# The second layer's beginning and its gates' guarding made inside the first layer's experts, tile by tile

### Which function is being tuned?

```python
x = L0_attn_X
# first layer
mod = (_silu(L0_c) @ L0_wmod).reshape(2, 6, 1, -1)
h = _layernorm(x) * (1 + ca) + sa
x = x + ga * _L0_attn_ref(h, ...)          # causal attention, 16 heads
h = _layernorm(x) * (1 + cb) + sb
x = x + gb * _L0_ffn_ref(h, ...)           # the best of 8 experts, all 8 computed
# second layer
mod = (_silu(L1_c) @ L1_wmod).reshape(2, 6, 1, -1)
ga = (2 * (ga >= 0) - 1) * jnp.maximum(jnp.abs(ga), 0.25)   # gb alike
h = _layernorm(x) * (1 + ca) + sa
rms = jnp.linalg.norm(h, axis=-1, keepdims=True) * 256 ** (-0.5)
xn = h / (rms + 1e-8)
u = _silu(xn @ u_w.T + u_b)
v = _silu(xn @ v_w.T + v_b)
x = x + ga * ((u * toeplitz_mix(v)) @ o_w.T + o_b + h)
h = _layernorm(x) * (1 + cb) + sb
x = x + gb * _L1_ffn_ref(h, ...)           # 2 of 8 experts, routed
```

### What was edited?

The first layer's stage buffers (`qa0`, `ka0`, `va0`) stay allocated through the second layer, and `h`, `xn`, `w_uv` and `w_o1` of the second layer are laid over them. In `top1_experts` all 32 tiles are written out. Behind a tile's own work each engine does one step of a "head": for batch 0 in tiles 6 to 16, for batch 1 in tiles 21 to 31. The gates are guarded in tiles 2 to 5 and 17 to 20, one operation in each, and the scales get their 1 in tiles 0 and 1. `layer1` no longer does these things for j = 0 and 1. In `projections` the order within a chunk is changed on VectorE and ScalarE.

```diff
+                    split(i, 0)
+                    rotate(i, 1, range(1))
                     rest_of_hT(i + 1, 1 - par)
-                    rotate(i, 1, range(1))
-                    split(i, 0)
                     rotate(i, 1, range(1, 2))
...
                 def chunk(i, par):
-                    if not first(i):
-                        split_first(i - 1, 1)
                     if not last_chunk(i):
                         center(i + 1)
                     if not first(i):
+                        split_first(i - 1, 1)
                         split_second(i - 1, 1)
                     if not last_chunk(i):
-                        round_hT(i + 1, 1 - par)
                         take_v(i)
                     split_first(i, 0)
+                    if not last_chunk(i):
+                        round_hT(i + 1, 1 - par)
                     split_second(i, 0)
...
+        minus_mean, squares = m.sb("c_minus_mean", [P, B, TPC]), m.sb("c_squares", [P, 2, D])
+        sign, mag = (m.sb("c_" + n, [P, B, D])[:, :, :] for n in ("sign", "mag"))
...
+        STEPS = ("spread", "power", "mean", "center", "scale", "shift", "square", "mean_square", "root", "invert", "unit")
+        HEAD_FROM = (6, 21)
+        head_at = {HEAD_FROM[j] + n: (j, step) for j in range(B) for n, step in enumerate(STEPS)}
+        MODS_AT, GATES_AT = {0: CA, 1: CB}, {2: GA, 17: GB}
...
         def all_tiles(engine, tile):
 
-            tile(0, 0, 2)
-            tile(1, 1, 2)
-            with engine.Fori(1, NT // 2 - 1) as i:
-                tile(2 * i, 0, 2)
-                tile(2 * i + 1, 1, 2)
-            tile(NT - 2, 0, 1)
-            tile(NT - 1, 1, 0)
+            for t in range(NT):
+                tile(t, t % 2, 2 if t < NT - 2 else NT - 1 - t)
 
         with nc.Block() as block:
             @block.sync
             def _(sp):
+                sp.dma_start(k.w_uv, a["w_uv"].rearrange("(k p) n -> p k n", p=P)).then_inc(k.w_loaded, 16)
+                sp.dma_start(k.w_o1, a["o_wT"].rearrange("(f p) n -> p f n", p=P)).then_inc(k.w_loaded, 16)
+                sp.dma_start(k.bias[:, :], a["b_uv"]).then_inc(k.w_loaded, 16)
+                sp.dma_start(k.toep[:, :, :], a["toep"]).then_inc(k.w_loaded, 16)
                 clear_last_stage(sp)
 
...
                     nc.gpsimd.tensor_tensor(h[:, par, :], h[:, par, :], k.mod1(0, t // JT, SB_), ALU.add).then_inc(h_ready, 1)
 
+                def head(t):
+                    j, step = head_at.get(t, (None, None))
+                    if step == "power":
+                        rows = rows_of_head(j)
+                        pool.wait_ge(head_ve, j + 1)
+                        nc.gpsimd.tensor_tensor(k.rstd[:, rows], k.ve[:, rows], k.neghalf[:, rows], ALU.pow).then_inc(head_rstd, 1)
+                    if step == "root":
+                        pool.wait_ge(k.h_ms, j + 1)
+                        nc.gpsimd.tensor_tensor(k.rms[:, 0, j, :], k.ms[:, 0, j, :], k.half[:, :], ALU.pow).then_inc(k.h_rms, 1)
+
                 def tile(t, par, more):
+                    head(t)
                     if more == 2:
                         scale(t + 2, par)
...
                         act.wait_ge(expert_psum, BANKS * t + e // EPB + 1)
                         nc.scalar.activation(terms[:, e - HALF, :], p_e[:, e // EPB, (e % EPB) * D:(e % EPB + 1) * D],
                                              ACT.Copy, scale=onehot[:, par, e:e + 1]).then_inc(taken_act, 1)
+                    head(t)
+
+                def head(t):
+                    j, step = head_at.get(t, (None, None))
+                    if step == "center":
+                        act.wait_ge(head_mean, j + 1)
+                        for u in range(TPC):
+                            row = j * JT + u
+                            last = nc.scalar.activation(k.h[:, 0, j, u, :], k.x[:, row, :], ACT.Identity,
+                                                        bias=minus_mean[:, j, u:u + 1], scale=k.rstd[:, row:row + 1])
+                        last.then_inc(head_centered, 1)
+                    if step == "square":
+                        act.wait_ge(k.h_ready, j + 1)
+                        for u in range(TPC):
+                            if j or u >= 2:
+                                act.wait_ge(k.h_squared, TPC * j + u - 1)
+                            nc.scalar.activation(squares[:, u % 2, :], k.h[:, 0, j, u, :], ACT.Square,
+                                                 accum_out=k.ss[:, 0, j, u:u + 1]).then_inc(k.h_squared, 1)
+                    if step == "unit":
+                        act.wait_ge(k.inv_ready, j + 1)
+                        for u in range(TPC):
+                            nc.scalar.activation(k.xn[:, j, u, :], k.h[:, 0, j, u, :], ACT.Copy, scale=k.inv[:, j, u:u + 1]
+                                                 ).then_inc(k.xn_ready, 1)
 
...
                     if more:
                         pick(t + 1, 1 - par)
+                    head(t)
+
+                c_head = Count(dve, head_own)
+
+                def head(t):
+                    if t in MODS_AT:
+                        dve.wait_ge(mod_copied, len(halves))
+                        part = k.mods[1][:, :, MODS_AT[t], :]
+                        c_head.step(nc.vector.tensor_scalar(part, part, 1.0, None, ALU.add))
+                    for t0, which in GATES_AT.items():
+                        gate_ = k.mods[1][:, :, which, :]
+                        if t == t0:
+                            c_head.step(nc.vector.tensor_scalar(sign, gate_, 0.0, 2.0, ALU.is_ge, ALU.mult))
+                        if t == t0 + 1:
+                            c_head.step(nc.vector.scalar_tensor_tensor(out=mag, in0=gate_, scalar=-1.0, in1=gate_,
+                                                                       op0=ALU.mult, op1=ALU.max))
+                        if t == t0 + 2:
+                            c_head.step(nc.vector.tensor_scalar(mag, mag, 0.25, None, ALU.max))
+                        if t == t0 + 3:
+                            c_head.step(nc.vector.scalar_tensor_tensor(out=gate_, in0=sign, scalar=-1.0, in1=mag,
+                                                                       op0=ALU.add, op1=ALU.mult))
+                    j, step = head_at.get(t, (None, None))
+                    if j is not None:
+                        rows, hh = rows_of_head(j), k.h[:, 0, j, :, :]
+                    if step == "spread":
+                        dve.wait_ge(k.x2_ready, rows.stop)
+                        aggregate_rows(nc, c_head, k, rows).then_inc(head_ve, 1)
+                    if step == "mean":
+                        dve.wait_ge(head_rstd, j + 1)
+                        nc.vector.scalar_tensor_tensor(out=minus_mean[:, j, :], in0=k.mean[:, rows], scalar=-1.0, in1=k.rstd[:, rows],
+                                                       op0=ALU.mult, op1=ALU.mult).then_inc(head_mean, 1)
+                    if step == "scale":
+                        dve.wait_ge(head_centered, j + 1)
+                        c_head.step(nc.vector.tensor_tensor(hh, hh, k.mod(1, j, CA), ALU.mult))
+                    if step == "shift":
+                        nc.vector.tensor_tensor(hh, hh, k.mod(1, j, SA), ALU.add).then_inc(k.h_ready, 1)
+                    if step == "mean_square":
+                        dve.wait_ge(k.h_squared, TPC * (j + 1))
+                        nc.vector.tensor_scalar(k.ms[:, 0, j, :], k.ss[:, 0, j, :], 1.0 / D, None, ALU.mult).then_inc(k.h_ms, 1)
+                    if step == "invert":
+                        dve.wait_ge(k.h_rms, j + 1)
+                        c_head.step(nc.vector.tensor_scalar(k.rms[:, 0, j, :], k.rms[:, 0, j, :], 1e-8, None, ALU.add))
+                        nc.vector.reciprocal(k.inv[:, j, :], k.rms[:, 0, j, :]).then_inc(k.inv_ready, 1)
 
...
                 all_tiles(dve, tile)
-                dve.wait_ge(mod_copied, len(halves))
-                for which in (CA, CB):
-                    nc.vector.tensor_scalar(k.mods[1][:, :, which, :], k.mods[1][:, :, which, :], 1.0, None, ALU.add).then_inc(mods_ready, 1)
...
                 sp.dma_start(ob_all[:, :], a["o_b"].partition_broadcast(P)).then_inc(small_loaded, 16)
-                sp.dma_start(w[:, :, :], a["w_uv"].rearrange("(k p) n -> p k n", p=P)).then_inc(w_loaded, 16)
-                sp.dma_start(bias[:, :], a["b_uv"]).then_inc(w_loaded, 16)
-                sp.dma_start(toep[:, :, :], a["toep"]).then_inc(w_loaded, 16)
-                sp.dma_start(wo[:, :, :], a["o_wT"].rearrange("(f p) n -> p f n", p=P)).then_inc(w_loaded, 16)
...
                 pool.wait_ge(ve_all, 1)
-                nc.gpsimd.tensor_tensor(k.rstd[:, :], k.ve[:, :], k.neghalf[:, :], ALU.pow).then_inc(rstd_all, 1)
-                nc.gpsimd.memset(half[:, :], 0.5).then_inc(power_set, 1)
-                pool.wait_ge(power_set, 1)
-                for j in range(B):
-                    root_mean_square(j)
```

(104 more changed lines are left out.)

### Where does the old version spend its time?

One profiled execution on the slowest core, in us unless ns is written; L12 is line 12 of the kernel. 1 busy time (PEld: TensorE's weight loads), 2 busy tenths in 40 slices (PEclk: granted clock), 3 DMA queues, 4 the chain that ended last, 5 costly groups with the idle time before them and its releaser, 6 DMA issues. The chain is left out here.

```text
span 2419.7 us, 38970 instructions
## 1 busy us (share of the span) xinstructions
PE 2186.0 (90%) x12976; PEld 1396.1 (58%) x12976; DVE 1670.5 (69%) x2718; ACT 1299.3 (54%) x2506; POOL 878.8 (36%) x1060
## 2 busy tenths in 40 slices
PE   7878999999999999988999599963999999999991
PEld 6752333333333333326777456643888898888891
DVE  7758787878778787815777778874555655555566
ACT  4533777777677777773332344421555555555553
POOL 4552330313121220212555422454345444445351
PEclk9986999999999999999999899985999999999996
DMA  5669025436161611003000100113544434444426
GB/s 199 147 161 124 1 77 110 84 86 115 55 130 57 124 72 46 1 16 121 1 0 0 34 1 1 36 44 125 182 146 142 145 136 140 162 170 142 138 75 222
DMA packets 127399, 227.92 MB, mean 94 GB/s; under 512 B 16689, under 2 KB 91057, under 8 KB 126833
## 3 DMA queue, kind: packets, MB, share of 16 engines
q1 hardware_dynamic: 112672, 180.95, 22.2%
q0 software_dynamic: 14544, 44.61, 11.0%
HBM read 146.65 MB, written 78.48 MB: 93 GB/s over the span
## 5 line engine op out<-in xcount | busy, mean ns | idle before, releaser
L232 DVE TENSOR_REDUCE tile_max<-p_m 128x2 f32<-128x1024 f32 (+1 forms) x628 | 641.9, 1065 | 133.8 <-PE p_m L224 66.7
L1021 ACT ACTIVATE probs<-p_s 128x512 f32<-128x512 f32 (+3 forms) x1280 | 596.4, 534 | 238.5 <-PE p_s L924 233.3
L2302 PE MATMUL p_up<-f_xT,f_w 128*128 128x512 f32 (+1 forms) x2304 | 464.5, 351 | 12.8 <-issue 5.9
L2302 PEld LDWEIGHTS p_up<-f_xT,f_w 128*128 128x128 f32 x2304 | 368.3, 189 | 66.4 <-issue 16.3
L864 POOL TENSOR_SCALAR_AFFINE_SELECT probs<-probs 128x128 f32<-128x128 f32 x512 | 145.3, 293 | 694.0 <-ACT probs L1021 685.2
L221 PE MATMUL p_m<-ka,qa 96*128 96x512 bf16 (+1 forms) x1256 | 352.3, 363 | 12.7 <-DVE tile_max L232 5.0
L924 PE MATMUL p_s<-qa,ka 99*128 99x512 bf16 (+3 forms) x1280 | 351.3, 351 | 13.1 <-ACT probs L1021 7.1
L2471 POOL TENSOR_TENSOR f_w<-f_raw,f_w 128x1024 fp32r<-128x1024 f32 x95 | 231.8, 2450 | 357.1 <-ACT f_w L2357 357.1
L938 PE MATMUL p_o<-probs,va 128*32 128x512 f32 (+3 forms) x2560 | 300.2, 541 | 0.8 <-issue 0.5
L2317 PE MATMUL p_y<-f_w,f_hidden 128*128 128x256 f32 x1872 | 251.1, 280 | 1.0 <-DVE f_hidden L2424 0.6
L221 PEld LDWEIGHTS p_m<-ka,qa 96*128 96x128 bf16 x1256 | 108.3, 99 | 237.7 <-DVE tile_max L232 135.7
(11 more groups left out here) (285 smaller groups left out, 2640.1 us busy)
## 6 DMA issues: line engine op xcount, KB each, us to landing
x_slots<-mods SPq DMA_DIRECT2D x73, 516.0 KB, 4.0
f_raw<-in_W SPq DMA_DIRECT2D x24, 1024.0 KB, 10.9
f_raw<-in_W1a SPq DMA_DIRECT2D x23, 1024.0 KB, 6.0
f_raw<-in_W1b SPq DMA_DIRECT2D x23, 1024.0 KB, 8.3
qk_scr<-parts SPq DMA_DIRECT2D x48, 256.0 KB, 2.8
qa<-qk_scr POOLq DMA_DIRECT2D x42, 256.0 KB, 15.6
ka<-qk_scr POOLq DMA_DIRECT2D x42, 256.0 KB, 17.4
g_ys<-y_rows SPq DMA_DIRECT2D x16, 512.0 KB, 8.8
```

Of the source, the lines that this page charges most:

```text
L232: return nc.vector.tensor_reduce(out=k.tile_max[:, 2 * hp:2 * hp + 2, i, bank], in_=products[:, :, 0:width], op=ALU.max, axis=AX.X)
L1021: nc.scalar.activation(probs[:, (buf * UNITS + n) % NPROBS, h, lo:CH], p_s[:, s_bank(("exp", HG * n + h), buf), lo:CH], ACT.Exp, scale=DH ...
L2302: last = nc.tensor.matmul(p_up[:, f % 2, ab, 0:size], w1[:, wh, ab * KT + kt, f * P:(f + 1) * P], xT[:, t % 2, xh, kt, 0:size], start=(kt, ...
```

### How fast was the old version?

| | |
|---|---|
| time, median of 3 runs | 2427.26 us (2424.31 to 2429.4) |
| the profiled execution | 2421.51 us, span 2419.7 us, mean granted clock 0.949 |
| TensorE (PE) busy | 2186.0 us (90%) |
| VectorE (DVE) busy | 1670.5 us (69%) |
| ScalarE (ACT) busy | 1299.3 us (54%) |
| GpSimd (POOL) busy | 878.8 us (36%) |
| 0 to 175 us (projections), TensorE busy | 140.22 us, granted clock 0.98 |
| 1270 to 1480 us (experts' end, second layer's beginning), TensorE busy | 175.19 us, granted clock 0.92 |
| 1680 to 2380 us (routed experts), TensorE busy | 674.22 us, granted clock 0.99 |

### Did it help?

Change in run time: -0.42%.

| | before | after |
|---|---|---|
| time, median | 2424.91 us (7 runs, 2423.21 to 2429.4) | 2416.28 us (7 runs, 2410.99 to 2418.69) |
| ratio | | 0.9958, 95% interval 0.9946 to 0.9969 |
| profiled execution | 2421.51 us, span 2419.7 us | 2412.45 us, span 2410.7 us |
| attention's first product starts | 176.43 us | 169.90 us |
| the experts' first product (`p_e<-wm`) starts | 1132.62 us | 1125.55 us |

A forecast was written before the change was run, and what follows sets the result against it. It took TensorE's idle wait for `l_xn` to bound the border, with VectorE and TensorE nearly level in the experts. Sum: 2427 - 18 (border) - 1 (clock) + 5 (experts) - 8 (projections) = 2405 us, range 2394 to 2416.

The forecast's parts named there:

- The border: Between the two layers: computing `l_xn` inside the experts takes 18 us off the path, plus 1 us for the clock.
- The projections: In the projections: moving `center` and `split` ahead removes half of TensorE's 2.8 us idle in six chunks, 8 us.
- The loop's turn: In the first layer's experts: writing the tiles out removes the turn of the loop, 15 times 0.35 us, 5 us back.
- The added work: In the experts: heads, gates and scales add about 13 us, perhaps 3 us fit into slack, which leaves 10 us.

### Why the prediction came out where it did

The forecast was 2405 us, a gain of 22 us; the kernel took 2416.28 us, a gain of 8.6 us. The direction was right, and the size was less than half of the forecast, at the slow end of the range. Point by point:

- The border, "18 us off the path, and 1 us for a clock that falls less". Right: from the last product of the experts to the first `p_uv` it was 28.5 us before and 10.1 us after, 18.4 us in all. Centering, squares and scaling of the first two chunks were no longer waited for. In the 6 us from the first `p_uv` on the granted clock was 0.82 in place of 0.70, which by my estimate is worth 0.7 us.
- The projections, "2.8 us idle in a chunk, half of it taken away, 8 us". Nearly right: attention started 6.5 us earlier, and with the old order put back alone it started 7.1 us later again and the kernel took 2425.4 us. The wait before the transpose went altogether; the one before the product fell from 1.56 to 0.86 us. That is more than half of the 2.8 us in a chunk, but later in the stage TensorE waited 2.25 us for `hT`, and a part was given back.
- The loop's turn, "5 us back". The mechanism was right and the size too small: with the tiles written out alone the kernel took 2412.6 us, and the experts 223.5 in place of 232.1 us. (The loop has 14 turns, not the forecast's 15; that is 0.35 us.) What the forecast left out is that the second tile of a turn was slow too, 6.69 us where written-out code takes 6.47.
- The added work, "about 13 us, 3 us of it fit into slack, which leaves 10 us". This is the step that failed. The same work cost 25.7 us in the experts (249.2 against 223.5 us), so they grew by 17 us and not by 5. The length was not far off, 15.5 us of VectorE's busy time by the trace. That a part of it fits into slack and the rest costs its own length was wrong. Taken out in turn, the gates gave back 4.3 us (5.6 us long), then the heads' four large operations 9.7 us (4.9 us long), and the last 11.7 us belong to what is left: VectorE's small operations (5.0 us long) and the heads' steps on ScalarE and GpSimd. These are lengths of single executions; between two kernels that differ in the projections alone the experts' length differed by 2.7 us.

The main cause of the measured outcome is this: a gain of 33.6 us (18.4 at the border, 6.5 in the projections, 8.7 from the loop) was met by 25.7 us that the operations put among the tiles cost. The rest of the change added nothing to what writing out the tiles gives by itself: that alone took 2412.6 us, all of it together 2416.28 us. The prediction took VectorE's busy time for work. Part of it was waiting: the sum of two SBUF operands takes 0.42 us alone and ends some 0.28 us after GpSimd's where GpSimd's came first. While VectorE is on time, its sum into `x` falls into a gap of GpSimd and a tile takes 6.49 us, TensorE's own pace. Made late by about one operation, it comes behind GpSimd's sum of pairs, takes 1.39 us, and the tile takes 7.2 us; the next tile begins as late, so nothing is caught up. The proof is the smallest one: with the tiles written out and a single operation of 1.22 us added behind tile 8, the experts took 14.8 us more and the kernel 18.5 us (2431.2 against 2412.6 us), all 20 tiles behind it at 7.16 to 7.18 us.

The Trainium skill, "SBUF — State Buffer", section "SBUF: two separate sides", says that VectorE and GpSimd share a pair of ports as "an exclusive lock, not a bandwidth split", held for a whole instruction by whichever starts first, where VectorE's operation has two SBUF inputs. The traces agree: with GpSimd 0.17 us ahead the first of the three sums took 0.83 us and ended 0.28 us behind GpSimd's operation, and with GpSimd held back by one more wait it took 0.415 us and the kernel 2406.3 us, 10 us less than with the change as made.

TensorE's clock was the second part, and it came with the waits. Four times in the changed kernel a wait of 1.14 to 1.69 us was followed by products at a lower granted clock: four groups of 12 products took 4.21, 5.47, 4.59 and 4.49 us in place of 3.04, together 6.6 us. With GpSimd held back, no wait behind the first tile was over 1.11 us, and no such group followed, so 6.6 of the 11.4 us that this gave back in the experts are the clock's. A wait's length doesn't decide alone: one of 1.17 us in the changed kernel, and two of 1.55 and 1.56 us with the gates put back into the second layer, were followed by products at full clock.

What stays open: a change without the four large operations and the gates still had 235.1 us in the experts, and whether VectorE's small operations or the heads' steps on GpSimd and ScalarE make those tiles late wasn't tried. Of the 18.6 us between the profiled executions with and without the one operation, 3.8 us lie outside the experts, 2.3 of them ahead of the operation; no run explains these.

### What carries over to other kernels?

Work is put into another stage at its own length only where the engine that gets it has slack after its waits for ports are taken off. Compare the same operation's duration with and without the neighbour engine at work; where it doubles, ask which order of the two holds when this engine comes late, and whether the pattern returns by itself. An order that happens to be good can be made firm with a wait: here one more wait of GpSimd took 10 us off. And run each part of a change alone: here the plainest part, the tiles written out, was worth as much as the whole.

### What did the runs show of the hardware?

- Which of VectorE and GpSimd starts first was set by code form. In the hardware loop GpSimd's product started 0.24 us after the end of the operation it waited for (1199.93 to 1200.17), and written out 0.09 us after (1360.99 to 1361.08), before VectorE's next sum. With the tiles written out and nothing else changed the first sum took 0.85 us in place of 0.41. Why the start comes later in the loop was not tried.
- Two paces of one and the same code, about 6.5 and 7.2 us a tile, each kept up by itself (6.47 us before the one added operation, 7.17 behind it); a fall of the granted clock, which holds TensorE back and lets VectorE catch up, brought the tiles back to 6.49 us (the tiles behind 1236 us in the changed kernel).
